# The last stage of an 8-core transformer kernel: the two-part tile loop becomes one straight loop, with larger groups

**Profiler page.** The page is one execution under the profiler, slowest core; times in us unless marked ns, Lnnn a source line. Parts: engine busy times, 40 slices in busy tenths (PEclk is TensorE's granted clock), DMA queues, the critical chain, the costliest instruction groups (busy, mean ns, idle before and its releaser), DMA issues.

```text
span 6331.6 us, 38852 instructions; the slowest of 8 cores (6267.6 to 6331.6 us)
## 1 busy us (share of the span) xinstructions
PE 2356.2 (37%) x11808; PEld 1225.8 (19%) x11808; DVE 1791.6 (28%) x2698; ACT 995.4 (16%) x1983; POOL 1440.4 (23%) x1048
## 2 busy tenths in 40 slices
PE   1345431562653643545660000033243333333343
PEld 0111110220221211222330000022133222222222
DVE  0013342332332334221134232122322222222222
ACT  0000032332332214212120000011110111111011
POOL 0000030110110124233232302132333323233332
PEclk8665555775776765777885555566566666656666
DMA  9850005004003010010105342400000000000000
GB/s 150 98 64 1 0 34 138 1 1 106 1 16 84 1 46 9 14 27 14 27 1 193 119 146 90 155 2 14 0 14 0 14 7 7 14 0 14 0 7 7
DMA packets 129578, 258.81 MB, mean 41 GB/s; under 512 B 16705, under 2 KB 79298, under 8 KB 124482
## 3 DMA queue, kind: packets, MB, share of 16 engines
q1 hardware_dynamic: 78786, 202.23, 10.1%
q0 software_dynamic: 50592, 54.11, 6.7%
HBM read 268.22 MB, written 42.21 MB: 49 GB/s over the span
## 4 chain that ended last, share of the span: by engine, by line
PE 33%; DVE 19%; DMA 16%; POOL 16%; issue 8%; ACT 6%; another core or an unknown queue 1%; DVEq 0%; SPq 0%; ACTq 0%; POOLq 0%
PE p4pm L129 8%; PE psm L129 7%; PE p3psv L129 6%; POOL p4tB L145 5%; DMA xkv<-xT 4%; POOL p4tA L145 4%; DMA wqsw2T<-w2T 3%; POOL XB L145 3%; DVE p4tA L145 3%; DVE Y L145 2%; DVE X L145 2%; DMA wqsw1T<-w1T 2%; DMA qbuf<-qTw 2%; DMA sbuf<-sTe 1%; PE p4pt L132 1%
## 5 line engine op out<-in xcount | busy, mean ns | idle before, releaser
L129 PE MATMUL p4pm<-p4xq,w1q 128*128 128x260 bf16 x2048 | 363.3, 359 | 578.7 <-ACT p4h L136 562.9
L145 POOL TENSOR_TENSOR p4tB<-p4h,cw 128x1024 f32<-128x1024 bf16 x128 | 308.7, 2411 | 585.5 <-ACT p4h L136 489.5
L145 POOL TENSOR_TENSOR Y<-Y,p2asb 128x416 f32<-128x416 f32 x120 | 144.4, 1236 | 1228.5 <-ACT p2bsb L136 1228.5
L129 PEld LDWEIGHTS p4pm<-p4xq,w1q 128*128 128x128 bf16 x2048 | 256.3, 127 | 684.7 <-issue 595.5
L129 PE MATMUL p4pm<-p4c,w2q 128*128 128x256 bf16 x2048 | 241.6, 284 | 292.1 <-DVE p4c L153 292.1
L129 PE MATMUL p3psv<-XB,w3w 128*128 128x416 bf16 x1280 | 274.5, 384 | 190.9 <-POOL XB L145 190.9
L129 PEld LDWEIGHTS p4pm<-p4c,w2q 128*128 128x128 bf16 x2048 | 207.8, 102 | 329.4 <-issue 297.6
L145 POOL TENSOR_TENSOR XB<-X,a3sb 128x416 bf16<-128x416 f32 x160 | 164.8, 1063 | 301.6 <-ACT a3sb L136 301.6
L145 DVE TENSOR_TENSOR p4tA<-p4tA,p4tB 128x1024 f32<-128x1024 f32 x128 | 156.8, 1225 | 255.3 <-POOL p4tB L145 255.2
L132 PE MATMUL p4pt<-idenb,p4xq 128*128 128x128 bf16 (+1 forms) x192 | 24.3, 306 | 530.9 <-ACT p4xq L136 507.3
L145 DVE TENSOR_TENSOR p4tA<-p4h,cw 128x1024 f32<-128x1024 bf16 x64 | 79.9, 1248 | 491.9 <-ACT p4h L136 491.9
(11 more groups left out here) (251 smaller groups left out, 4400.0 us busy)
## 6 DMA issues: line engine op xcount, KB each, us to landing
xkv<-xT POOLq DMA_DIRECT2D x32, 1024.0 KB, 17.3
wqsw1T<-w1T SPq DMA_DIRECT2D x16, 2048.0 KB, 9.3
wqsw2T<-w2T SPq DMA_DIRECT2D x64, 512.0 KB, 3.9
qbuf<-qTw SPq DMA_DIRECT2D x96, 256.0 KB, 3.7
sbuf<-sTe SPq DMA_DIRECT2D x96, 256.0 KB, 4.3
xspill<-X SPq DMA_DIRECT2D x2, 8320.0 KB, 27.4
X<-xin SPq DMA_DIRECT2D x1, 8320.0 KB, 50.1
xrb<-xspill SPq DMA_DIRECT2D x5, 1664.0 KB, 10.2
```

The costliest lines, as they stand in the source:

```text
L129: e.matmul(o, l, r, start=s, stop=p), inc, 1)
L145: e.tensor_tensor(o, a, b, p), inc, 1)
```

**Starting point.**

- median of 3 runs: 6301.5 us (6295.67 to 6307.99)
- the profiled execution: 6333.14 us, span 6331.6 us (slowest core)
- spans of the 8 cores: 6267.6 to 6331.6 us
- mean granted TensorE clock of the cores: 0.641 to 0.645
- busy: PE, DVE, POOL, ACT: 2356.2 (37%), 1791.6 (28%), 1440.4 (23%), 995.4 (16%) us
- the last stage alone, 4100 to 6331 us: PE, DVE, POOL, ACT: 796.99, 591.37, 721.54, 292.72 us

**Reference program.**

```python
def act_quant(x):
    scale = 127.0 / jnp.clip(jnp.max(jnp.abs(x), axis=-1, keepdims=True), 1e-05)
    return jnp.clip(jnp.round(x * scale), -128, 127) / scale
def bit_linear(x, w):                       # forward value: act_quant(x) @ weight_quant(w).T
    ...
h = bit_linear(x, w1)                       # 1024 -> 4096
h = depthwise_conv1d(h.transpose(0, 2, 1), conv_w, conv_b)   # 3 taps along the sequence
h = jax.nn.silu(h.transpose(0, 2, 1))
y = bit_linear(h, w2)                       # 4096 -> 1024
x = _layernorm(x + y)
```

**Change tried.** The front and the back of a tile are emitted one behind the other, with single buffers. Casts go in turn to three engines. The convolution and the second quantization work on groups of 8 chunks; the hidden buffer holds 16, and the convolution of a half begins when its 16 chunks are there. The first quantization takes turns between two scratch slots. The scale of the hidden values is no longer multiplied in before the second projection but when its result leaves PSUM, on DVE instead of ACT. A debugging log that emits no instruction goes too.

```diff
-    QW4 = 4 * OW
+    QW4 = 8 * OW
...
-    hbuf = k.sb("p4h", [128, 8 * TW], BF16)
+    hbuf = k.sb("p4h", [128, 16 * TW], BF16)
...
-    def p4_front_a(t):
-        b = t % 2
+    for t in range(JB):
         a = t * TW
         k.wait("sync", "p4y", k.val("p4y"))
...
-        vcm = k.dma("gpsimd", cmr[b][:], io["cmrow"][0:1, a:a + TW], "p4cmd")
-        k.wait("scalar", "p4xd", vx)
...
+        vcm = k.dma("sync", cmr[:], io["cmrow"][0:1, a:a + TW], "p4cmd")
+        engs = ("scalar", "vector", "gpsimd")
...
         for ch in range(DCH):
-            k.cp("scalar", xq[b][:, ch * TW:(ch + 1) * TW],
-                 xc[b][:, ch * TW:(ch + 1) * TW], inc="p4cst")
+            k.cp(engs[ch % 3], xq[:, ch * TW:(ch + 1) * TW], xc[:, ch * TW:(ch + 1) * TW],
+                 inc="p4cst")
...
         for ch in range(DCH):
-            sl = tF[:]
-            k.wait("gpsimd", "p4qa0", k.val("p4qa0"))
...
+            s = ch % 2
+            sl = tA[:, s * TW:(s + 1) * TW]
+            k.wait("gpsimd", f"p4qa{s}", k.val(f"p4qa{s}"))
...
-                if hc16 % 4 == 3:
-                    conv_group(hh, hc16 // 4)
...
+            conv_quarter(hh, 0)
+            conv_quarter(hh, 1)
...
-        for qq in range(8):
-            q0 = qq * 4
...
+        for qq in range(4):
+            q0 = qq * 8
...
-            k.stt("vector", c3, tA3, -MAGIC, r3b, ALU.add, ALU.mult, inc="p4hqw")
+            k.tsc("vector", c3, tA3, MAGIC, None, ALU.subtract, inc="p4hqw")
...
-            v1 = k.cp("scalar", tB[:, 0:OW], pm[:, 0:OW], inc="p4oe")
+            k.wait("vector", "p4om", k.val("p4om"))
+            k.wait("vector", "p4yb", k.val("p4yb"))
+            v1 = k.tt("vector", tB[:, 0:OW], pm[:, 0:OW], rb2[:, OW:2 * OW], ALU.mult,
+                      inc="p4oe")
...
-    for t in range(JB + 1):
-        if t < JB:
-            p4_front_a(t)
-        if t >= 1:
-            p4_back(t - 1)
-        if t < JB:
-            p4_front_b(t)
```

More of the change, by code:

```diff
@@ L53, in __init__ @@
         self.ops = {e: [] for e in self.ENGINES}
-        self.log = {}
         self.sems = {}
@@ L101, in _post @@
         self.ops[eng].append(lambda e, fn=fn, h=h, k=inck: fn(e).then_inc(h, k))
[L102 to L105, removed]
         return s[1]
@@ L113, in wait @@
         self.ops[eng].append(lambda e, h=h, v=v: e.wait_ge(h, v))
[L114 to L117, removed]
     def dma(self, q, out, in_, inc, **kw):
@@ L1360, in emit_phase4 @@
     OW = 256
-    QW4 = 4 * OW
[L1362 to L1368, removed]
-    hbuf = k.sb("p4h", [128, 8 * TW], BF16)
+    QW4 = 8 * OW
+    xc = k.sb("p4x", [128, DCH * TW], F32)
+    cmr = k.sb("p4cm", [1, TW], F32)
+    xq = k.sb("p4xq", [128, DCH * TW], BF16)
+    hbuf = k.sb("p4h", [128, 16 * TW], BF16)
     tA = k.sb("p4tA", [128, QW4], F32)
-    tB = k.sb("p4tB", [128, QW4 + 2 * OW], F32)
+    tB = k.sb("p4tB", [128, QW4], F32)
     cbuf = k.sb("p4c", [128, 32 * OW], BF16)
     y4n = k.sb("p4yn", [128, DCH * OW], F32)
+    rowq = k.sb("p4rq", [1, 2 * TW], F32)
+    rowq2 = k.sb("p4rq2", [1, 2 * OW], F32)
     cmt = k.sb("p4cmt", [128, 8], F32)
+    rb1 = k.sb("p4rb1", [128, 2 * TW], F32)
+    rb2 = k.sb("p4rb2", [128, 2 * OW], F32)
+    rb3 = k.sb("p4rb3", [128, 2 * OW], F32)
     ps_mm = [k.ps(f"p4pm{j}", [128, TW], F32) for j in range(2)]
@@ L1378, in emit_phase4 @@
     k.memset("vector", cmt[:], 0.0)
-    k.memset("vector", cmtF[:], 0.0, inc="p4mz")
-    k.wait("vector", "p4mz", k.val("p4mz"))
-    def p4_front_a(t):
-        b = t % 2
+    for t in range(JB):
         a = t * TW
@@ L1387, in p4_front_a @@
         k.wait("sync", "p4cst", k.val("p4cst"))
-        vx = k.dma("sync", xc[b][:].rearrange("p (c w) -> p c w", c=DCH),
+        vx = k.dma("sync", xc[:].rearrange("p (c w) -> p c w", c=DCH),
                    io["xstate"].rearrange("p (c n) -> p c n", c=DCH)[:, :, a:a + TW], "p4xd")
-        k.wait("gpsimd", "p4rowm", k.val("p4rowm"))
-        vcm = k.dma("gpsimd", cmr[b][:], io["cmrow"][0:1, a:a + TW], "p4cmd")
-        k.wait("scalar", "p4xd", vx)
-        k.wait("scalar", "p4hm", k.val("p4hm"))
-        k.wait("scalar", "ns_qs", k.val("ns_qs"))
+        vcm = k.dma("sync", cmr[:], io["cmrow"][0:1, a:a + TW], "p4cmd")
+        engs = ("scalar", "vector", "gpsimd")
+        for eng in engs:
+            k.wait(eng, "p4xd", vx)
+            k.wait(eng, "p4hm", k.val("p4hm"))
+            k.wait(eng, "ns_qs", k.val("ns_qs"))
         for ch in range(DCH):
-            k.cp("scalar", xq[b][:, ch * TW:(ch + 1) * TW],
-                 xc[b][:, ch * TW:(ch + 1) * TW], inc="p4cst")
+            k.cp(engs[ch % 3], xq[:, ch * TW:(ch + 1) * TW], xc[:, ch * TW:(ch + 1) * TW],
+                 inc="p4cst")
         k.wait("tensor", "p4cst", k.val("p4cst"))
@@ L1406, in p4_front_a @@
                 k.tr(ps_t[0:w, ch * 128:(ch + 1) * 128],
-                     xq[b][:, ch * TW + off: ch * TW + off + w], idenb[:],
+                     xq[:, ch * TW + off: ch * TW + off + w], idenb[:],
                      inc=("p4tr" if ch == DCH - 1 else None))
             k.wait("vector", "p4tr", k.val("p4tr"))
-            k.red("vector", cmtF[0:w, pi:pi + 1], ps_t[0:w, :], ALU.max, absval=True,
+            k.red("vector", cmt[0:w, pi:pi + 1], ps_t[0:w, :], ALU.max, absval=True,
                   inc="p4red")
@@ L1413, in p4_front_a @@
             pi += 1
[L1415 to L1423, removed]
         npiece = pi
-        vcm = k.val("p4cmd")
-        k.wait("gpsimd", "p4xd", k.val("p4xd"))
         k.wait("vector", "p4red", k.val("p4red"))
-        k.tsc("vector", cmtF[:, 4:4 + npiece], cmtF[:, 0:npiece], 1e-5, None, ALU.max,
+        k.tsc("vector", cmt[:, 4:4 + npiece], cmt[:, 0:npiece], 1e-5, None, ALU.max,
               inc="p4sc")
         k.wait("vector", "p4sc", k.val("p4sc"))
-        k.recip(cmtF[:, 0:npiece], cmtF[:, 4:4 + npiece], inc="p4sc")
+        k.recip(cmt[:, 0:npiece], cmt[:, 4:4 + npiece], inc="p4sc")
         k.wait("vector", "p4sc", k.val("p4sc"))
-        k.tsc("vector", cmtF[:, 0:npiece], cmtF[:, 0:npiece], 127.0, None, ALU.mult,
+        k.tsc("vector", cmt[:, 0:npiece], cmt[:, 0:npiece], 127.0, None, ALU.mult,
               inc="p4sc")
-        k.tsc("vector", cmtF[:, 4:4 + npiece], cmtF[:, 4:4 + npiece], kq1[:, 0:1], None,
+        k.tsc("vector", cmt[:, 4:4 + npiece], cmt[:, 4:4 + npiece], kq1[:, 0:1], None,
               ALU.mult, inc="p4sc")
@@ L1438, in p4_front_b @@
         k.wait("tensor", "p4rbe", k.val("p4rbe"))
-        k.wait("tensor", "p4rbe2", k.val("p4rbe2"))
-        k.wait("tensor", "p4rbe3", k.val("p4rbe3"))
         for (off, w, pi2) in pieces:
-            k.tr(ps_bc[0][0:1, off:off + w], cmtF[0:w, pi2:pi2 + 1], iden[0:w, 0:w])
-            k.tr(ps_bc[1][0:1, off:off + w], cmtF[0:w, 4 + pi2:5 + pi2], iden[0:w, 0:w],
+            k.tr(ps_bc[0][0:1, off:off + w], cmt[0:w, pi2:pi2 + 1], iden[0:w, 0:w])
+            k.tr(ps_bc[1][0:1, off:off + w], cmt[0:w, 4 + pi2:5 + pi2], iden[0:w, 0:w],
                  inc=("p4trr" if off + w >= TW else None))
@@ L1446, in p4_front_b @@
         k.wait("scalar", "p4bc", k.val("p4bc"))
-        k.wait("scalar", "p4rowm", k.val("p4rowm"))
         k.cp("scalar", rowq[0:1, 0:TW], ps_bc[0][0:1, 0:TW], inc="p4row")
@@ L1451, in p4_front_b @@
         k.wait("vector", "p4cmd", vcm)
-        k.tt("vector", rowq[0:1, 0:TW], rowq[0:1, 0:TW], cmr[b][0:1, 0:TW],
-             ALU.mult, inc="p4rowm")
+        k.tt("vector", rowq[0:1, 0:TW], rowq[0:1, 0:TW], cmr[0:1, 0:TW], ALU.mult,
+             inc="p4rowm")
         k.wait("tensor", "p4rowm", k.val("p4rowm"))
         k.mm(ps_bc[0][:], ones1[:], rowq[0:1, 0:TW], start=True, stop=True)
-        k.mm(ps_bc[1][:], ones1[:], rowq[0:1, TW:2 * TW], start=True, stop=True,
-             inc="p4bc")
+        k.mm(ps_bc[1][:], ones1[:], rowq[0:1, TW:2 * TW], start=True, stop=True, inc="p4bc")
         k.wait("scalar", "p4bc", k.val("p4bc"))
         k.wait("scalar", "p4qm", k.val("p4qm"))
-        k.wait("scalar", "p4he", k.val("p4he"))
-        k.cp("scalar", rb1[b][:, 0:TW], ps_bc[0][:], inc="p4rbe")
-        k.cp("scalar", rb1[b][:, TW:2 * TW], ps_bc[1][:], inc="p4rbe")
+        k.wait("scalar", "p4qa0", k.val("p4qa0"))
+        k.wait("scalar", "p4qa1", k.val("p4qa1"))
+        k.cp("scalar", rb1[:, 0:TW], ps_bc[0][:], inc="p4rbe")
+        k.cp("scalar", rb1[:, TW:2 * TW], ps_bc[1][:], inc="p4rbe")
         vrbe = k.val("p4rbe")
@@ L1467, in p4_front_b @@
             k.wait("sync", "p4rbe", vrbe)
-            k.dma("sync", io["dbg_rb1"], rb1[b][:], "p4dbgg")
+            k.dma("sync", io["dbg_rb1"], rb1[:], "p4dbgg")
             k.wait("gpsimd", "p4dbgg", k.val("p4dbgg"))
         for ch in range(DCH):
-            sl = tF[:]
-            k.wait("gpsimd", "p4qa0", k.val("p4qa0"))
-            vq1 = k.tt("gpsimd", sl, xc[b][:, ch * TW:(ch + 1) * TW], rb1[b][:, 0:TW],
-                       ALU.mult, inc="p4qm")
-            k.wait("vector", "p4qm", vq1)
@@ L1476, in p4_front_b @@
```

(115 more changed lines are left out.)

**After the run.** New time over old: 0.9744, so faster.

| | median | range | runs |
|---|---|---|---|
| before | 6309.25 us | 6295.67 to 6334.01 | 10 |
| after | 6147.59 us | 6125.6 to 6180.66 | 10 |

The ratio is 0.9744 (95% interval 0.9722 to 0.9766): 161.7 us faster. 6,180 us were predicted, in a range of 6,125 to 6,250.

What follows compares the result with a forecast made beforehand. No engine was taken to bound the last stage, a chain of hand-overs; 7 us from convolution, 7 from quantization, 1 from the front and 1 at the end were put together as 15 us per tile, 120 for eight: 6,180 us, range 6,125 to 6,250.

Steps and rivals of the forecast that it cites:

- The front: Store to next first projection, 35 us before: net 1 us less per tile after offsetting parts.
- the second quantization: Quantizing the hidden values: 35 us in eight rounds becomes 28 us in four with a plain subtract, 7 less per tile.
- The section with the first projection, the convolution and SiLU: Last stage, per tile: from 127 us to 120 us, so 7 us less.
- 34 us of projecting: Convolution section after: 256 matmuls for 32 chunks, 30.8 us as in the second projection plus 3 us for a second slow start.
- 86 us of elementwise work: Convolution section after: four double-size groups at 21.5 us each per tile, nearly the same elementwise work as before.
- The way to the other side: TensorE at 1.2 GHz through each half's 16 chunks: about 29 us per tile instead of 6, kernel about 6,365 us.
- eight rounds of 15.2 us: Convolution section before: rounds of four chunks, with 5.7 us for the first four chunks making 127 us per tile.
- The load behind the store: Front: the x load, issued right behind the 1 MB store, may queue behind it, about 5 us worse.
- the last maximum on the path: Front: the last maximum comes onto the path, 1 us worse.
- Two scratch slots: Front: two slots in turn let POOL run ahead, about 5 us better.
- the casts on three engines: Casts spread over three engines save 1 us in the front and 1 us at the end of a tile.

**Why the prediction was right.**

The prediction forecast 120 us less, and 161.7 us were measured. Its mechanism was right in each section, and one term was mis-sized.

The main cause of the gain is the larger group in the two elementwise sections (the convolution with SiLU, and the second quantization), with the simpler quantizing operation beside it, and not the straight loop. With the groups back at 4 chunks, the early start of the convolution and the old quantizing operation put back, and only the straight loop kept, the kernel took 6306.4 us against 6307.8 for the kernel before: nothing was left of the gain. With groups of 4 alone put back it took 6235.06 us instead of 6147.59, 87 us, more than half of the gain; with the old quantizing operation alone put back it took 6188.7, 41 us.

Point by point, per tile (a round is the work on one group, a double round that on a group of 8 chunks):

- The section with the first projection, the convolution and SiLU was predicted to shrink by 7 us and shrank by 11.7. The prediction added it up from 34 us of projecting, which measured 33.6 (the time in which a convolution group waits for its chunks, median over the tiles), and 86 us of elementwise work, which measured 82.6. The second is the term that was mis-sized. The prediction took a double round at 21.5 us, against twice 11.3 for the single rounds, and so counted 4.4 us per tile for halving the number of operations; from its first POOL operation to the end of SiLU a double round measured 20.1 against 2 x 10.9. Fixed costs of 0.15 to 0.21 us in each of six operations on the path, and the hand-overs between them, gave 8.05 us per tile (124.03 against 115.98 us with only the group size changed).
- The rest of that section, about 3.6 us (127.67 less 124.03), belongs to projecting 16 chunks in one piece, for which the prediction had counted 3 us; the pieces took 17.1 and 16.4 us. Before, two of the four chunks of each group but the first lay in PSUM ahead of time, so the elementwise work waited for 18 of the 32 chunks, and it waited 38.5 us; afterwards it waits for 30 chunks, and 33.6 us. The granted clock was 0.50 (1.2 GHz) and 0.67 in two of the rounds before, a mean of the two levels 1.2 and 2.4 GHz, against 0.89 and 0.82 in the two long pieces. What the overlap had saved, the low clock had taken. The way to the other side that the prediction named, 1.2 GHz through all 16 chunks, did not come about: only the first two or three chunks of a piece were 1.73 us apart, the others 0.90.
- One reading came out by luck. For the time before, the prediction took eight rounds of 15.2 us, the shortest round of that tile. Seven rounds took 15.8 us on average, and the eighth, behind which no chunk is projected, 11.2; the sums are the same, 121.6 and 121.8.
- The second quantization was predicted to shrink by 7 us and shrank by 7.7. Two runs split it: with eight rounds instead of four it took 3.44 us more, with the scale multiplied in again 4.25 us more, together 7.7.
- The front was predicted to come out even and grew by 0.7 us. Its parts offset as forecast. The load behind the store cost 4.3 us (9.2 us passed from the store to the first cast, where 4.8 had passed from the end of the quantization to the first cast; 5 predicted), and the last maximum on the path 1.5 (1 predicted). Two scratch slots saved 4.2 us (quantizing took 10.2 instead of 14.3; 5 predicted), and the casts on three engines 1.4 (1 predicted). That the double buffer of the old loop hid little is shown by its own trace: the load was issued only at the end of the quantization before, and those 4.8 us of it stood on the path there too.
- The casts on three engines were to save 1 us at the end of a tile; that section shrank by 1.4.

The sum predicted was 15 us per tile; 20.4 were read from the traces. 4.7 of the 5.4 us between them lie in the convolution section.

The 8.05 us of the group size can be accounted for from durations. Six operations of a round have 0.15 to 0.21 us of fixed time each, 1.05 us together; the hand-overs inside a round are 0.63 us (10.88 us less the six durations), and from the end of SiLU to the next group it is 0.3. Four rounds fewer make 4 x 1.98, 7.9 us.

With groups of 4, an early start of the convolution and the straight loop the convolution section took 128.93 us, 1.3 more than in the kernel before; measured from there the one piece of 16 chunks is worth 4.9 us rather than 3.6. The straight loop thus costs something in this section, and the traces show where: from the start of a group's last cast to the start of its convolution it takes 0.75 us instead of 0.55, eight times a tile. In the loop's code three more semaphore waits stand ahead of each group; whether they are the reason was not tried.

**What to carry to other kernels.**

In a chain in which DVE, POOL and ACT hand one tile to each other, count the operations on the path, and take the fixed part of each from two sizes in the trace; doubling the tile and halving the rounds is worth that part and the hand-overs for each round saved, here 1.98 us. Before pricing the loss of a double buffer, look at when the load is issued: a second buffer whose load waits for the end of the quantization before hides little, and one buffer with its load issued as soon as its last reader is done took 10.1 us per tile off the path. An overlap that cuts TensorE's work into short pieces may save nothing: here pieces of two chunks ran at a granted clock of 0.50 to 0.67, and the elementwise work waited longer for 18 chunks (38.5 us) than for 30 in long pieces (33.6 us).

**What was not expected of the hardware.**

When DVE and POOL start on the same hidden buffer at once, they do not overlap: the second to get through takes about the sum of both. Mostly POOL is the one that is held, 5.75 us instead of 3.61 beside a DVE operation of 2.29. Where POOL started a little sooner, DVE was held, 5.42 us instead of 2.29 (timeline of the kernel after, the second convolution group of a half):

```profile
5155.84 3.60 POOL L136 TENSOR_TENSOR p4tB<-p4h,cw 128x2048 f32<-128x2048 bf16 x1 [3.66 <-ACT p4c L132]
5156.18 5.42 DVE L136 TENSOR_TENSOR p4tA<-p4h,cw 128x2048 f32<-128x2048 bf16 x1 [7.74 <-ACT p4c L132]
```

So the first two operations of each group, on two engines, cost what they would cost one behind the other, less about 0.15 us. The Trainium skill, "SBUF — State Buffer", section "SBUF: two separate sides", calls the port pair that DVE and GpSimd share an exclusive lock, held for the whole instruction by whichever starts first, among others where a DVE operation has two inputs in SBUF and the GpSimd one reads SBUF, as here; the trace agrees in both orders.
